# Edge attention of a graph network: weighted one-hots made on ScalarE, GELU spread over the groups

## What was changed

ScalarE makes the weighted one-hots instead of VectorE. VectorE compared a row of column numbers with the edge's destination and multiplied by the weight, one instruction a tile. ScalarE does it with two activations a tile: the distance `|n - dst|`, written as bf16 to `Otmp`, and `relu(pE - pE * distance)`, which is `pE` where the distance is 0 and 0 where it is 1 or more. A second small copy per chunk holds `-pE` in `nE`. ScalarE's order of work changes with it: before, all GELUs of chunk c + 2 stood at the start of iteration c; now they are spread over its groups, one one-hot group ahead of each, and the three softmax steps of chunk c + 1 stand at fixed groups. The first one-hot group of chunk c + 1 stands at the end of iteration c.

```diff
--- before.py
+++ after.py
@@ -550,6 +550,7 @@
         at = [sb(f"at{i}", [P, KM]) for i in range(2)]
         zE = sb("zE", [P, KM])
         pE = [sb(f"pE{i}", [P, KM]) for i in range(2)]
+        nE = [sb(f"nE{i}", [P, KM]) for i in range(2)]
         prod = [x[:, :, :].rearrange("p t e -> p (t e)").bitcast(f32)[:, 0:129] for x in Ob]
 
         odt_d = nc.dram_tensor("dst_onehots", [P, NT, P], bf16).ap()
@@ -1203,17 +1204,6 @@
                             v.wait_ge(z_in.h, z_in.at(c - 1))
                         v.tensor_tensor(zE[:, 0:K], at[c % 2][:, 0:K], e_w[:, T0[c]:T0[c + 1]], ALU.mult).then_inc(attn_done.h, 1)
 
-                    def weighted_onehots(c, q):
-                        gq = T0[c] // 4 + q
-                        v.wait_ge(put_done.h, put_done.at(c))
-                        if gq >= 3:
-                            v.wait_ge(sg_done.h, sg_done.at(4 * gq - 9))
-                        for i in range(4):
-                            t = 4 * gq + i
-                            ins = v.tensor_scalar(O[gq % 3][:, i, :], iota_f[:, :], e_ld[:, t:t + 1], pE[c % 2][:, 4 * q + i:4 * q + i + 1],
-                                                  ALU.is_equal, ALU.mult)
-                        ins.then_inc(o_done.h, 1)
-
                     def add(t, b):
                         c = chunk_of[t]
                         v.wait_ge(sg_done.h, sg_done.at(t))
@@ -1236,10 +1226,7 @@
                             if c >= 0:
                                 blocks = values.take(T0[c] // 4 + q)
                                 if q == 0:
-                                    weighted_onehots(c, 0)
                                     sm.rescale(v, c, blocks[0], D)
-                                if q + 1 < n:
-                                    weighted_onehots(c, q + 1)
                                 values.fetch(T0[c] // 4 + q + 1)
                                 for i in range(4):
                                     add(T0[c] + 4 * q + i, blocks[i])
@@ -1312,26 +1299,54 @@
 
                 @block.scalar
                 def _(a):
-                    def gelus(c):
-                        for q in range(SIZES[c] // 4):
-                            a.wait_ge(sum_done.h, sum_done.at(T0[c] // 4 + q))
-                            x = R2[:, slot(c, 4 * q):slot(c, 4 * q) + 4, 0:D]
-                            a.activation(x, x, ACT.Gelu).then_inc(gelu_done.h, 1)
+                    def gelu(c, q):
+                        a.wait_ge(sum_done.h, sum_done.at(T0[c] // 4 + q))
+                        x = R2[:, slot(c, 4 * q):slot(c, 4 * q) + 4, 0:D]
+                        a.activation(x, x, ACT.Gelu).then_inc(gelu_done.h, 1)
 
                     def put(c):
                         K = SIZES[c]
                         a.wait_ge(pt_done.h, pt_done.at(c))
-                        if c >= 2:
-                            a.wait_ge(o_done.h, o_done.at(T0[c - 1] // 4 - 1))
+                        a.activation(nE[c % 2][:, 0:K], psP[:, 0:K], ACT.Copy, scale=-1.0)
                         a.activation(pE[c % 2][:, 0:K], psP[:, 0:K], ACT.Copy).then_inc(put_done.h, 1)
 
+                    def weighted_onehots(c, q):
+
+                        gq = T0[c] // 4 + q
+                        tmp = Otmp[gq % 2]
+                        if gq >= 2:
+                            a.wait_ge(o_done.h, o_done.at(gq - 2))
+                        for i in range(4):
+                            ins = a.activation(tmp[:, i, :], iota_f[:, :], ACT.Abs, scale=-1.0, bias=e_ld[:, 4 * gq + i:4 * gq + i + 1])
+                        alink(a, ins)
+                        a.wait_ge(put_done.h, put_done.at(c))
+                        if gq >= 3:
+                            a.wait_ge(sg_done.h, sg_done.at(4 * gq - 9))
+                        for i in range(4):
+                            k = 4 * q + i
+                            ins = a.activation(O[gq % 3][:, i, :], tmp[:, i, :], ACT.Relu, scale=nE[c % 2][:, k:k + 1], bias=pE[c % 2][:, k:k + 1])
+                        ins.then_inc(o_done.h, 1)
+
                     for c in range(-2, NCH):
-                        if c + 2 < NCH:
-                            gelus(c + 2)
-                        if 0 <= c + 1 < NCH:
-                            sm.keep_carries(a, c + 1)
-                            sm.exps(a, c + 1)
-                            put(c + 1)
+                        n = SIZES[c] // 4 if c >= 0 else 1
+                        nxt, ahead = 0 <= c + 1 < NCH, c + 2 < NCH
+                        if ahead:
+                            for x in share(c + 2, 0, n):
+                                gelu(c + 2, x)
+                        for q in range(n):
+                            if c >= 0 and q + 1 < n:
+                                weighted_onehots(c, q + 1)
+                            if ahead and q + 1 < n:
+                                for x in share(c + 2, q + 1, n):
+                                    gelu(c + 2, x)
+                            if nxt and q == at_group(0.4, n):
+                                sm.keep_carries(a, c + 1)
+                            if nxt and q == at_group(0.6, n):
+                                sm.exps(a, c + 1)
+                            if nxt and q == at_group(0.8, n):
+                                put(c + 1)
+                        if nxt:
+                            weighted_onehots(c + 1, 0)
 
         def edge_sums(table, following):
             marks = row_marks(3)
```

## What the kernel has to compute

```python
x_j, x_i = h[src], h[dst]
t = gelu(concatenate([x_j, edge_vector], axis=1) @ Wt + bt, approximate=False)
q, k = x_i @ Wq + bq, t @ Wk + bk
attn = sum(k * q, axis=-1, keepdims=True) * edge_type / d_sqrt
m = segment_max(attn, dst)
e = exp(attn - m[dst])
a = e / (segment_sum(e, dst)[dst] + EPS_SM)
aggr = segment_sum(a * (t @ Wv + bv), dst)
return residual + gelu(aggr, approximate=False)
```

## Where the time went without the edit

| | |
|---|---|
| Time, median of 3 runs | 5436.32 us (5435.8 to 5437.84) |
| The profiled execution's own time | 5444.0 us |
| Its span in the profile | 5442.3 us |
| Busy: TensorE matmul, VectorE, ScalarE, GpSimd | 61%, 59%, 36%, 64% of the span |
| Edge attention, from the first gather to the last matmul of a tile | about 4076 to 4733 us |
| Granted TensorE clock, 4140 to 4440 us and 4440 to 4735 us | 0.61 and 0.62 of full speed |

### One profiled run, no edit

The page is one execution under the profiler, slowest core; times in us unless marked ns, Lnnn a source line. Parts: engine busy times, 40 slices in busy tenths (PEclk is TensorE's granted clock), DMA queues, the critical chain, the costliest instruction groups (busy, mean ns, idle before and its releaser), DMA issues. The chain is left out here.

```text
span 5442.3 us, 75869 instructions
## 1 busy us (share of the span) xinstructions
PE 3342.7 (61%) x19122; PEld 2692.3 (49%) x19122; DVE 3223.6 (59%) x11361; ACT 1964.7 (36%) x5172; POOL 3461.8 (64%) x3528
## 2 busy tenths in 40 slices
PE   4878447777477774566636666466655666754445
PEld 4877435555354443445525555355544555533334
DVE  7766548888566765445554455344575877733334
ACT  5222158877344443344424444244441222210000
POOL 0777757775377772777547774777727777047773
PEclk9887668877778886555555556555565666555555
DMA  6333254543244441222222222322223333111112
GB/s 244 110 105 107 71 127 126 127 124 89 85 127 124 124 109 50 81 77 77 52 66 81 78 77 53 85 82 77 75 33 131 125 126 123 31 43 53 53 53 36
DMA packets 296425, 492.01 MB, mean 90 GB/s; under 512 B 118151, under 2 KB 202070, under 8 KB 290759
## 3 DMA queue, kind: packets, MB, share of 16 engines
q0 software_dynamic: 125952, 291.63, 21.2%
q1 hardware_dynamic: 170055, 195.53, 11.0%
HBM read 398.14 MB, written 88.83 MB: 89 GB/s over the span
## 5 line engine op out<-in xcount | busy, mean ns | idle before, releaser
L1005 PE MATMUL bank<-ring,O 128*128 128x264 f32 (+2 forms) x4400 | 1314.0, 453 | 391.7 <-DVE acc L903 362.4
L903 DVE TENSOR_TENSOR acc<-acc,bank 128x264 f32 (+2 forms) x2200 | 754.4, 343 | 1057.9 <-PE bank L1005 846.0
L1005 PEld LDWEIGHTS bank<-ring,O 128*128 128x128 f32 x4400 | 954.9, 277 | 672.0 <-DVE acc L903 519.6
L1051 ACT ACTIVATE Otmp<-iota_f,meta 128x128 bf16<-128x128 f32 x2200 | 694.3, 387 | 0.0
L844 POOL DMA_INDIRECT ring<-table_l0b,meta x440 | 453.5, 1031 | 260.8 <-POOLq L1635 127.0
L1356 POOL DMA_INDIRECT ring<-table_l,meta x440 | 415.9, 945 | 307.0 <-ACTq L1345 173.3
L889 DVE TENSOR_TENSOR ring<-ring 128x256 f32<-128x256 f32 (+1 forms) x1100 | 566.6, 524 | 68.1 <-ACT ring L1078 63.9
L844 POOL DMA_INDIRECT ring<-table_l1a,meta x440 | 437.1, 993 | 225.6 <-issue 126.2
L1171 POOL DMA_INDIRECT ring<-table_l,meta x440 | 421.6, 958 | 245.6 <-issue 131.3
L844 POOL DMA_INDIRECT ring<-table_l0c,meta x440 | 427.5, 972 | 230.3 <-issue 124.9
L844 POOL DMA_INDIRECT ring<-table_l0a,meta x440 | 450.6, 1024 | 190.0 <-issue 120.9
(11 more groups left out here) (349 smaller groups left out, 6816.5 us busy)
## 6 DMA issues: line engine op xcount, KB each, us to landing
ODT<-dst_onehots SPq DMA_DIRECT2D x105, 640.0 KB, 4.0
sorted_edges<-padt SPq DMA_DIRECT2D x20, 1452.0 KB, 30.7
ring<-sorted_edges SPq DMA_DIRECT2D x21, 1320.0 KB, 5.9
evr<-in_edge_attr SPq DMA_DIRECT2D x51, 512.0 KB
ring<-table_l,meta POOLq DMA_INDIRECT x880
dst_onehots<-ODT SPq DMA_DIRECT2D x21, 640.0 KB, 3.9
ring<-table_l0a,meta POOLq DMA_INDIRECT x440
ring<-table_l0b,meta POOLq DMA_INDIRECT x440
```

The costliest lines, as they stand in the source:

```text
L903: v.tensor_tensor(a, a, psS[t % 3][:, 0:WS], ALU.add).then_inc(ac_done.h, 1)
L1005: pe.matmul(psS[t % 3][:, 0:WS], O[gq % 3][:, i % 4, :], ring[:, slot(c, i), 0:WS], start=True, stop=True).then_inc(sg_done.h, 1)
L1051: ins = a.activation(tmp[:, i, :], iota_f[:, :], ACT.Abs, scale=-1.0, bias=e_ld[:, t + i:t + i + 1])
```

## A guess before measuring

The prediction took GpSimd's gathers, 25.1 us a chunk, as the new limit in the edge attention. Savings of 49 us and 10 us made 59 us at most, taken as 54 us for imperfect overlap: 5382 us, range 5366 to 5414.

## On the chip

The kernel now needs 0.84% less time.

The changed kernel takes 5390.52 us (median of 4 runs, 5382.53 to 5393.1) against 5436.06 us for the kernel before (median of 4, 5429.45 to 5437.84): 45.5 us less, ratio 0.9916 with a 95% interval of 0.9899 to 0.9933. It is faster, inside the stated range, by less than the 54 us that were forecast.

The account below looks back on a forecast made before the run.

Parts of the forecast that it names:

- VectorE sets the pace before, with GpSimd 2 us a chunk behind it: Edge attention before the change: VectorE's chunk of 20 tiles takes 27.2 us, GpSimd's gathers 25.1 us.
- VectorE's own chunk falls to 22 to 24 us: Edge attention: VectorE loses one-hots of 5.6 us a chunk, some covering matmul waits, leaving an estimated 22 to 24 us.
- The gathers become the limit at about 25.1 us a chunk: Edge attention after the change: GpSimd's gathers limit the chunk at 25.1 us, not VectorE at 22 us.
- The last gather starts 15.6 us earlier: End of the gathers: the last one starts 15.6 us earlier at best, at 4628, and lands by about 4633.
- VectorE adds up the gathered rows of the last chunk as soon as the last gather has landed, 49 us earlier: End of edge attention: the last chunk's sums, now starting at about 4682, follow gathers landed by about 4633; 49 us go.
- The 52 tiles behind it save 10 us more: Tail of edge attention: the 52 tiles behind the last chunk's row sums save perhaps 10 us more.
- The two terms: End of edge attention: 49 us from the last chunk's earlier sums and 10 us from 52 tiles, 59 us at most.
- 5 us off for ScalarE's waits: Edge attention: for imperfect overlap of ScalarE's in-order waits the gain was taken as 54 us instead of 59 us.
- ScalarE needs about 0.316 us for each of the two new instructions, and stays under VectorE and GpSimd: Edge attention: 40 new ScalarE instructions at 0.316 us add 12.6 us a chunk; about 21 us in all, under both engines.
- The way to slower, a switch of tables at every group: ScalarE in edge attention: ten table loads a chunk instead of two, about 30 us a chunk, 5496 us; chance of slower 0.07.
- the predicted 21 us of ScalarE: ScalarE's chunk in edge attention: 18.3 us for new instructions, GELUs and table loads, about 21 with small work and waits.

## Afterwards

### Why the prediction was right in its main mechanism and 8 us too high in the gain

The main cause: the edge attention was held by VectorE's round of work for a chunk of 20 tiles, 27.3 us, and taking the weighted one-hots off VectorE shortened it until GpSimd's gathers, 20 times 1.26 us, held it at 25.15 us instead. With the one-hots moved alone, and ScalarE's GELUs together at the start of a chunk, the kernel took 5399.54 us, 37.2 us less than before; with only the GELUs and softmax steps spread over the chunk it took 5436.11 us, as before. With a fifth of the gathers left out, the changed kernel fell by 39 us to 5351.33 us and the kernel before by only 9.3 us to 5427.5 us: the gathers limit the one and hardly the other. With these gathers left out of both kernels the change brings 5427.5 - 5351.33 = 76.2 us instead of 45.5 us. The gathers did not become quicker or slower by the change: one takes 958 ns in the mean before and 956 ns after.

Point by point:

- *VectorE sets the pace before, with GpSimd 2 us a chunk behind it*: right. With a fifth of the gathers left out the chunk of the kernel before stayed at 27.38 us. That GpSimd waited only 15.6 us there understates its lead: it ran ahead, so that VectorE's row sums of a chunk started 2.5 us behind the start of its last gather in the second chunk and 29.2 us behind it in the sixteenth, and it began to wait about then.
- *VectorE's own chunk falls to 22 to 24 us, not by the full 5.6 us of its one-hots, because some of them covered matmuls it would wait for anyway*: right in the size. A chunk that waits for no gather takes 23.5 us in the changed kernel, and 23.60 us in the mean with fewer gathers: 3.7 us less than before. The reason given covers half of the missing 1.9 us: with fewer gathers VectorE idles 6.5 us a chunk, before the change 5.6 us. The other half is that its busy time falls by only 4.7 us (21.8 to 17.1 us), as the records of the one-hots overlapped with those of the instructions beside them. TensorE's mean granted clock in these chunks also rose, from 0.62 to 0.67 of full speed (0.68 with all gathers); what that gave the chain no run separates, but the 25.15 us don't hang on it, as the gathers set them.
- *The gathers become the limit at about 25.1 us a chunk*: right, 25.15 us.
- *The last gather starts 15.6 us earlier*: 14.1 us, counted from the first gather (553.4 us instead of 567.5 us).
- *VectorE adds up the gathered rows of the last chunk as soon as the last gather has landed, 49 us earlier*: this step failed. Counted from the first gather, these row sums start 565.7 us after it instead of 607.7 us: 42.0 us earlier, at 4630.95 us, 12 us behind the start of the last gather (4618.6 us), and without a wait for it. The last chunk has 12 tiles, whose gathers take 12 x 1.26 = 15.1 us; the chunk of work in front of its row sums takes 23.5 us. So at the end the chain through VectorE is the longer of the two again, by 8.4 us. That is most of the 7.0 us by which the step was too high; the rest are 1.5 us of the last gather's start the same way, and 1.7 us the other way, as these row sums had started at 4683.67 us before, not at 4682 us.
- *The 52 tiles behind it save 10 us more*: this term was mis-sized too, 3.7 us. From the start of those row sums to the last matmul took 48.8 us before and takes 45.1 us now. The two terms gave 42.0 + 3.7 = 45.7 us instead of 59 us. The prediction had taken 5 us off for ScalarE's waits without working them out, and so ended at 54 us; that TensorE's matmuls then waited 5.4 us for ScalarE's one-hots there is agreement by luck.
- *ScalarE needs about 0.316 us for each of the two new instructions, and stays under VectorE and GpSimd*: 0.32 us for the distance, 0.41 us for the ReLU with its two per-edge operands. It is busy 20.1 us of a 25.15 us chunk. Where the gathers set the pace this holds nothing up: all 16 waits of TensorE for a one-hot, 13.2 us with weight loads counted too, lie behind 4634 us, in the last 52 tiles.

That last point shows in TensorE's timeline of the changed kernel for the last 12 tiles, behind the instruction that brings their weights to ScalarE (start us, us, instruction; idle time ahead in brackets):

```profile
4665.57 0.18 ACT L1310 ACTIVATE nE<-bank 128x12 f32<-128x12 f32 x1 [1.39 <-PE bank L751]
4668.71 2.09 PE L1273 MATMUL bank<-ring,O 128*128 128x129 f32 x8 [1.91 <-ACT O L1327]
4671.55 2.09 PE L1273 MATMUL bank<-ring,O 128*128 128x129 f32 x8 [0.76 <-ACT O L1327]
4674.40 1.88 PE L1273 MATMUL bank<-ring,O 128*128 128x129 f32 x7 [0.76 <-ACT O L1327]
```

TensorE's matmuls of a group take 2.09 us and each group waits for ScalarE's one-hots: the groups start 4671.55 - 4668.71 = 2.84 us apart, which is the 1.3 + 1.55 us that ScalarE needs for four distances and four ReLUs. In the kernel before, the same tiles:

```profile
4724.39 0.18 ACT L1326 ACTIVATE pE<-bank 128x12 f32<-128x12 f32 x1 [1.25 <-PE bank L750]
4725.97 1.11 DVE L1213 TENSOR_SCALAR O<-iota_f,meta,pE 128x128 f32<-128x128 f32 x4
4728.70 1.10 DVE L1213 TENSOR_SCALAR O<-iota_f,meta,pE 128x128 f32<-128x128 f32 x4
```

There VectorE made a group of one-hots every 2.73 us. From the weights to the last matmul's start the last 12 tiles took 4732.51 - 4724.39 = 8.1 us before and take 4676.07 - 4665.57 = 10.5 us now: here the change loses 2.4 us.

The page "ScalarE: Activation LUTs" of the Trainium skill (section "What ACT_TABLE_LOAD costs") states that each per-partition pointer operand adds about 93 ns to an activation. The trace agrees: the ReLU with pointers for scale and bias has a mean of 482 ns, the distance with a pointer for the bias alone 388 ns, 94 ns apart. The two differ in function and types as well, so no run here shows the pointer's price by itself.

- *The way to slower, a switch of tables at every group, would have cost about 60 us*: it didn't come. (Eight more loads of 1.28 us would have added 10.3 us to the predicted 21 us of ScalarE, 31.3 us a chunk and not the 30 us that it was priced at.) The edge attention has 45 table loads of 1.28 us, as before, and none at the one-hots, though they stand right behind GELUs and exps in turn. The same page of the Trainium skill says in its section "Table sets: the hidden batching unit" that cheap functions, ReLU and the absolute value among them, are part of every set. The trace agrees, with 0 loads at 880 such activations.

### What to carry to other kernels

When work is taken off the engine that sets the pace, read the next engine's own time for the same unit of work, here 25.2 us of gathers behind 27.3 us of VectorE: it caps the gain, whatever the work removed was worth (here 5.6 us a chunk, of which 2.2 us became time). The cap holds in the steady part only; at the end of a pipeline compare the limiting engine's last, shorter unit with the chain that runs beside it. And price an engine that takes over the work at the tail too, where its slack from the steady part is gone: here the last 12 tiles became 2.4 us longer.

### What the runs showed of the hardware

The gathers are issued evenly, but their rows don't arrive evenly. In the changed kernel VectorE waits for gathered rows at 8 of the 17 chunks, for up to 5 us, though the mean chunk is that of 20 gathers. One of these waits ends at 4408.19 us, 6 us behind the start of the chunk's last gather (4402.20 us); at that time the loads of 1320 KB and 640 KB for later chunks were issued, at 4402.23 and 4404.18 us. For the chunk behind it the 1320 KB load was issued 0.9 us after the last gather's start (4428.54 and 4427.61 us), and its row sums ran at 4431.35 us without a wait.

The same split runs through all 17 chunks. VectorE waits at the 8 whose 1320 KB load was issued between 1.7 us before and 0.8 us after the start of the last gather, and their row sums start 5.8 to 7.1 us behind that start. It doesn't wait at the 9 whose load came 0.9 to 2.2 us after it, and their row sums start 3.5 to 5.2 us behind. In the second to fourth chunk, where VectorE waits too but no such load is near, the rows were there after 2.5 us. That the loads hold the last gathers up is argued from these times; no run moved the loads.
